# Two buffers for the split weight halves, and a second head group transposed between sequences

### What is the reference?

```python
xn = _rms_norm(x, g_norm) * (1.0 + scale) + shift      # scale, shift = split(cond @ W_emb + b_emb)
q, k, v = heads(xn @ W_qkv)
attn = softmax(einsum('bhqd,bhkd->bhqk', _rms_norm(q, g_q), _rms_norm(k, g_k)) * d ** (-0.5))
o = einsum('bhqk,bhkd->bhqd', attn, v)
y = o + o @ W_out
h = y @ down_w + down_b                                 # width 256
topi, gate = top2(softmax(y @ router_w + router_b - COST_LAMBDA * cost))
out = sum_k gate_k * expert[topi_k](h) + 0.1 * shared(h)   # gelu(gelu(h) @ w1 + b1) @ w2 + b2
return x + out @ up_w + up_b + gelu(y) @ core_w + core_b
```

### What does the change do?

- The split halves leave half_split and take two buffers in passage, the memory of the attention output's transposed parts (oT, gyT), with a store semaphore for each; ScalarE waits for a sequence's stores before it writes oT. The halves stand in steps 1, 3, 5 and so on to 13 or 15, where they stood in steps 3 to 20.
- Head group 1 of the next sequence is transposed and split between the sequences, as group 0 is; all eight first stacks are issued there. Groups 2 and 3 stay in steps 4 and 8, a little later within the step.
- At the start the first projection's last chunks, x_T(1), split_x(1) and the transposes change their order. The zero fill of y_scratch and slots_scratch moves from the start to step 14 of sequence 0 in SyncE's program, which is ahead of the loads of x for sequences 4 to 7 (step 16).

```diff
-            HALF_STEPS = [()] + [(3, 6, 9, 12, 15, 18, 20)] + [(3, 5, 8, 10, 13, 15, 18, 20)] * 2 + [(3, 6, 9, 12, 15, 18, 20)] * (NB - 5) + [()]
+            HALF_STEPS = [()] + [(1, 3, 5, 7, 9, 11, 13)] + [(1, 3, 5, 7, 9, 11, 13, 15)] * 2 + [(1, 3, 5, 7, 9, 11, 13)] * (NB - 5) + [()]
...
+            def half_buf(u):
+                return passage[:, 2 * (u % 2):2 * (u % 2) + 2, :]
+
+            def wait_halves(eng, b):
+
+                n = sum(len(steps) for steps in HALF_STEPS[:b + 1])
+                if HALF_STEPS[b]:
+                    eng.wait_ge(d_split[0], 16 * ((n + 1) // 2))
+                    eng.wait_ge(d_split[1], 16 * (n // 2))
...
+            T_STEPS = tuple(HG * (g - 1) for g in range(2, NG))
...
-                    sp.dma_start(split_dram[:, u, :, :], half_split[:].bitcast(F32)).then_inc(d_split, 16)
+                    sp.dma_start(split_dram[:, u, :, :], half_buf(u).bitcast(F32)).then_inc(d_split[u % 2], 16)
...
-                for h in range(HG):
+                for h in range(2 * HG):
                     build_stack(0, h)
                 for b in range(NB):
                     for s in range(HEADS + LAG):
-                        if s == 1:
-                            for h in range(HG, 2 * HG):
-                                build_stack(b, h)
...
+                        if b == 0 and s == HEADS - 2:
+                            fill_zeros()
                         if b == 0 and s == HEADS:
                             sp.wait_ge(v_wsplit.sem, NPART)
                             for later in range(4, NB):
                                 load_x(later)
...
                 def half_hi(u):
                     act.wait_ge(d_half[u % 2], 16 * (u // 2 + 1))
-                    if stored_before_half(u):
-                        act.wait_ge(d_split, 16 * stored_before_half(u))
-                    act.activation(half_split[:, 0, :], half_src[:, u % 2, :], ACT.Copy).then_inc(a_half, 1)
+                    if u >= 2:
+                        act.wait_ge(d_split[u % 2], 16 * (u // 2))
+                    act.activation(half_buf(u)[:, 0, :], half_src[:, u % 2, :], ACT.Copy).then_inc(a_half, 1)
...
+                x_affine(1)
                 act.wait_ge(p_const, P_VONES)
                 copy_chunk(0, 4)
-                split_hi(W_OUT_PARTS)
                 copy_chunk(0, 5)
                 T_hi(0, 0)
-                x_affine(1)
+                split_hi(W_OUT_PARTS)
+                T_hi(0, 1)
...
-                        if s % HG == 0 and s // HG + 1 < NG:
+                        if s in T_STEPS:
                             T_hi(b, s // HG + 1)
...
+                    wait_halves(act, b)
                     for i in range(2):
                         act.wait_ge(e_oT, 2 * b + i + 1)
...
+                    if b + 1 < NB:
+                        T_hi(b + 1, 1)
                     if b + 2 < NB:
                         x_affine(b + 2)
...
+                dve.wait_ge(e_qkv, 6)
+                split_x(1)
                 T_lo(0, 0)
-                split_x(1)
+                T_lo(0, 1)
...
-                        if s % HG == 1 and s // HG + 1 < NG:
-                            T_lo(b, s // HG + 1)
...
+                        if s - 1 in T_STEPS:
+                            T_lo(b, s // HG + 1)
...
+                x_T(1)
                 for n in range(4, 6):
                     for c in range(KC):
                         qkv(0, n, c)
-                x_T(1)
                 qk_T(0, 0)
                 for b in range(NB):
                     for s in range(HEADS + LAG + 1):
-                        if s % HG == 0 and s // HG + 1 < NG:
-                            qk_T(b, s // HG + 1)
                         if s < HEADS and b + 1 < NB:
                             qkv(b + 1, s // HG, s % HG)
+                        if b == 0 and s == 0:
+                            qk_T(0, 1)
+                        if s in T_STEPS:
+                            qk_T(b, s // HG + 1)
...
                     down(b)
+                    if b + 1 < NB:
+                        qk_T(b + 1, 1)
                     core(b, 0)
```

More of the change, by code:

```diff
@@ L285, in adaln_moe_program @@
             e_core, v_core, e_ghT, a_ghT, v_ghT = sem("e_core"), sem("v_core"), sem("e_ghT"), sem("a_ghT"), sem("v_ghT")
-            d_half, a_half, p_half, d_split = [sem("d_half0"), sem("d_half1")], sem("a_half"), sem("p_half"), sem("d_split")
+            d_half, a_half, p_half = [sem("d_half0"), sem("d_half1")], sem("a_half"), sem("p_half")
+            d_split, d_ght = [sem("d_split0"), sem("d_split1")], sem("d_ght")
             d_bias, p_bias = sem("d_bias"), sem("p_bias")
@@ L402, in store_ght @@
                     sp.wait_ge(v_ghT, b + 1)
-                    sp.dma_start(ght_dram[:, b, :, :], half_split[:].bitcast(F32)).then_inc(d_split, 16)
+                    sp.dma_start(ght_dram[:, b, :, :], half_split[:].bitcast(F32)).then_inc(d_ght, 16)
                 sp.wait_ge(e_ada, E_ADA)
@@ L411, in _, with fill_zeros @@
                 sp.dma_start(sb1_col[:], a["s_b1"]).then_inc(d_misc, 16)
[L412 to L415, removed]
-                for h in range(HG):
+                def fill_zeros():
+                    sp.wait_ge(p_const, P_ZEROS)
+                    sp.dma_start(y_dram.rearrange("(n p) d -> p n d", p=P),
+                                 gh_tok[:, 0, :].unsqueeze(1).to_broadcast([P, (MAXT + 1) * ST // P, L])).then_inc(d_yzero, 16)
+                    sp.dma_start(slots_dram.rearrange("(e r) d -> e r d", r=REGION)[:, 0, :], gh_tok[0:E, 0, :]).then_inc(d_yzero, 16)
+                for h in range(2 * HG):
                     build_stack(0, h)
@@ L435, in _ @@
                             sp.wait_ge(e_qkv, 6 * NB)
-                            sp.wait_ge(d_split, 16 * (NHALF + NB - 1))
+                            wait_halves(sp, NB - 2)
+                            sp.wait_ge(d_ght, 16 * (NB - 1))
                             load_gh(sp, ght_early, 0)
@@ L441, in _ @@
                     if b + 1 < NB:
-                        for h in range(HG):
+                        for h in range(2 * HG):
                             build_stack(b + 1, h)
                     store_ght(b)
-                sp.wait_ge(d_split, 16 * (NHALF + NB))
+                sp.wait_ge(d_ght, 16 * NB)
                 sp.wait_ge(d_yzero, 32)
@@ L504, in half_lo @@
                     pool.wait_ge(a_half, u + 1)
-                    pool.tensor_tensor(half_split[:, 1, :], half_src[:, u % 2, :], half_split[:, 0, :].bitcast(F32),
+                    pool.tensor_tensor(half_buf(u)[:, 1, :], half_src[:, u % 2, :], half_buf(u)[:, 0, :].bitcast(F32),
                                        ALU.subtract).then_inc(p_half, 1)
@@ L648, in _ @@
                             exp(b, s - LAG)
-                        if s % HG == 0 and s // HG + 1 < NG:
+                        if s in T_STEPS:
                             T_hi(b, s // HG + 1)
-                        if s == 2:
-                            for h in range(HG, 2 * HG):
-                                build_high(b, h)
                         if 2 * HG <= s + 2 < HEADS:
@@ L683, in _ @@
                         load_table(ACT.Exp)
+                    if b + 1 < NB:
+                        for h in range(HG):
+                            build_high(b + 1, h)
                     act.wait_ge(e_ghT, b + 1)
-                    if stored_before_ght(b):
-                        act.wait_ge(d_split, 16 * stored_before_ght(b))
+                    if b >= 1:
+                        act.wait_ge(d_ght, 16 * b)
                     else:
@@ L690, in _ @@
                     if b + 1 < NB:
-                        for h in range(HG):
+                        for h in range(HG, 2 * HG):
                             build_high(b + 1, h)
@@ L916, in _ @@
                         dve.tensor_tensor(logits[:, b * TB + t, :], down_bank[t][:, L:LE], router_bias[:], ALU.add).then_inc(v_logits, 1)
+                    if b + 1 < NB:
+                        T_lo(b + 1, 1)
                     if b == NB - 1:
```

### What does the profiler show before the change?

One profiled execution on the slowest core, in us unless ns is written; L12 is line 12 of the kernel. 1 busy time (PEld: TensorE's weight loads), 2 busy tenths in 40 slices (PEclk: granted clock), 3 DMA queues, 4 the chain that ended last, 5 costly groups with the idle time before them and its releaser, 6 DMA issues. The chain is left out here.

```text
span 865.3 us, 14627 instructions
## 1 busy us (share of the span) xinstructions
PE 754.6 (87%) x4969; PEld 665.7 (77%) x4969; DVE 509.3 (59%) x1216; ACT 357.3 (41%) x680; POOL 212.0 (24%) x216
## 2 busy tenths in 40 slices
PE   5959897897989879798898998888889689999998
PEld 1748786796877779688687787787779689999965
DVE  2848756654846655584575665563745345554686
ACT  3733653353434335244443444434344244444411
POOL 0213014214322421432243242201200110161240
PEclk9869999999989999998999999989899899999999
DMA  7983235525624742552563472456536688742143
GB/s 299 329 269 74 98 92 170 165 60 163 192 98 110 207 146 86 147 164 81 147 192 109 103 219 92 114 159 282 195 110 208 213 289 261 245 121 73 44 141 121
DMA packets 77295, 138.18 MB, mean 160 GB/s; under 512 B 11665, under 2 KB 47914, under 8 KB 74290
## 3 DMA queue, kind: packets, MB, share of 16 engines
q1 hardware_dynamic: 59282, 95.18, 34.6%
q0 software_dynamic: 6096, 28.32, 9.8%
q10 hardware_dynamic: 11856, 13.90, 5.8%
HBM read 62.37 MB, written 49.82 MB: 130 GB/s over the span
## 5 line engine op out<-in xcount | busy, mean ns | idle before, releaser
L1039 PE MATMUL ps_pv<-v_rows,att 128*128 128x96 f32 x1024 | 138.9, 280 | 30.2 <-ACT att L599 25.4
L1039 PEld LDWEIGHTS ps_pv<-v_rows,att 128*128 128x128 f32 x1024 | 130.5, 198 | 33.9 <-ACT att L599 26.9
L813 DVE TENSOR_REDUCE rowmax<-ps_s 128x2 f32<-128x512 f32 x128 | 88.2, 691 | 81.5 <-PE ps_s L991 80.8
L599 ACT ACTIVATE att<-ps_a 128x512 f32<-128x512 f32 x128 | 75.9, 594 | 110.8 <-PE ps_a L1019 110.8
L934 PE MATMUL ps_mm<-early,xt_or_ght 128*128 128x512 f32 x172 | 81.6, 475 | 21.4 <-ACT qkraw L565 13.9
L505 POOL TENSOR_TENSOR half_split<-half_src,half_split 128x512 fp32r<-128x512 f32 x44 | 56.1, 1275 | 107.0 <-ACT half_split L605 107.0
L1445 DVE CAST hid_hi<-hid_f 128x256 fp32r<-128x256 f32 x118 | 35.6, 302 | 75.2 <-ACT hid_f L1373 74.3
L494 POOL TENSOR_TENSOR sq<-qkraw 128x512 f32<-128x512 f32 x28 | 29.1, 1041 | 196.0 <-ACT qkraw L565 196.0
L1019 PE MATMUL ps_a<-stacks 100*128 100x256 f32 x256 | 59.9, 316 | 16.8 <-issue 11.4
L935 PE MATMUL ps_mm<-early,xt_or_ght 128*128 128x512 f32 x172 | 72.2, 420 | 0.0
L936 PE MATMUL ps_mm<-early,xt_or_ght 128*128 128x512 f32 x172 | 71.8, 417 | 0.0
(11 more groups left out here) (358 smaller groups left out, 1854.0 us busy)
## 6 DMA issues: line engine op xcount, KB each, us to landing
split_scratch<-half_split SPq DMA_DIRECT2D x44, 512.0 KB, 3.0
stacks<-group_T SPq DMA_DIRECT2D x256, 64.0 KB, 2.1
half_src<-in_e_w SPq DMA_DIRECT2D x40, 256.0 KB, 3.7
ring_late<-split_scratch POOLq DMA_DIRECT2D x9, 1024.0 KB, 5.6
stacks<-group_T ACTq DMA_DIRECT2D x128, 64.0 KB, 2.2
early<-split_scratch POOLq DMA_DIRECT2D x7, 1024.0 KB, 5.2
y_scratch<-gh_tok SPq DMA_DIRECT2D x1, 6400.0 KB
early<-split_scratch SPq DMA_DIRECT2D x6, 1024.0 KB, 12.7
```

The lines of the kernel that those rows point to most:

```text
L599: act.activation(att[:, h % 4, :], b_a[h % 2][:], ACT.Exp).then_inc(a_exp, 1)
L813: dve.tensor_reduce(rowmax[:, (h // HG) % 2, :, h % HG], b_s[h % 2][:].rearrange("p (t k) -> p t k", t=TB), AX.X, ALU.max).then_inc(v_max, 1)
L1039: mm = pe.matmul(b_pv[:, o:o + PVW], att[:, h % 4, k * SEQ + t * P:k * SEQ + (t + 1) * P], v_rows[:, k, h * VW:h * VW + PVW], start=k == 0 ...
```

### How fast was the old version?

| | us |
|---|---|
| median of 3 runs (lowest, highest) | 869.65 (869.47, 877.1) |
| the profiled execution, its own time | 867.1 |
| span of the profile | 865.3 |
| busy in the span: TensorE (matmul) | 754.6 (87%) |
| busy: VectorE, ScalarE, GpSimd | 509.3, 357.3, 212.0 |
| half_hi on ScalarE (L605), 44 of them: busy, idle just before | 27.8, 58.4 |
| half_lo on GpSimd (L505), 44 of them: busy, mean of one | 56.1, 1.275 |
| store of a split half: median from issue to landing | 3.0 |
| load of a half: median from issue to landing | 3.7 |
| zero fill of y_scratch: 6400 KB in one DMA, issued at | 32.5 |

### Did it help?

Run time went down by 4.1%.

The kernel takes 834.96 us (median of 4 runs, 831.24 to 840.29) where the kernel before took 869.56 us (median of 4, 866.98 to 877.1): a ratio of 0.9593, 95% interval 0.9513 to 0.9673. The profiled execution has 829.5 us of span, at a mean granted clock of 0.967, against 865.3 us and 0.949.

The account below looks back on a forecast made before the run. TensorE sets the pace with unchanged work, so only idle time and low clock can change. The terms -30 - 10 - 5 + 15 give -30 us, kept as -26 us: 844 us, range 830 to 862.

Parts of the forecast that it names:

- the waits of TensorE for ScalarE would fall by 30 of 37 us: Sequences 1 to 6: two buffers remove four fifths of TensorE's 37 us waiting for exponentials and projection copies, 30 us.
- the clock would give back 10 us: Sequences 1 to 6: low clock after each sequence's idle stretch costs about 1.7 us; six times, 10 us more gained.
- the start would give 5 us: Start: the early second head group and the fill's move let the first scores begin some 5 us sooner.
- the fill would cost 15 us: Sequence 0: x loads queue behind the 6400 KB fill; about 13 us ScalarE stall plus 2 us low clock, once.
- 4 us should be kept back: Loads of halves, 4 steps ahead of use: some removed waits return there, so -30 us becomes -26 us.

### Why the prediction came out as it did

The main cause of the measured outcome is the second buffer for the split halves. With it alone, at the old steps, the kernel took 833.96 us against 869.45 us before; with everything changed except the buffer it took 873.31 us. The whole change took 834.96 us: its other parts gained about 10 us in sequences 1 to 6, and its moved fill lost about 12 us in sequence 0.

The prediction said 844 us (830 to 862) and faster; the time lies inside the range, 9 us below the middle. Term by term:

- That the waits of TensorE for ScalarE would fall by 30 of 37 us: 37.2 us (23.3 for exponentials, 13.9 for the projection's copies) became 6.6 us, so 30.6 us. The mechanism was as described: ScalarE works in order, its copy of a half waited up to 7.2 us for the store of the one before, and the exponentials stood behind it. But the prediction took the 7.22 us as happening once in each sequence: it is the one longest wait. In the other sequences the longest is between 2.4 and 6.0 us, and all six have one of 2.4 to 3.4 us at their last half.
- That the clock would give back 10 us: it was more. The same matmul records of sequences 1 to 6 were busy 17.7 us less, as the granted clock rose from 0.95 to 1.00 there. The prediction counted six long waits at 1.7 us each; TensorE had ten of more than 2 us, each with a clock of 0.50 to 0.75 in the 3 us behind it, and ten at 1.7 us would be 17 us (an estimate). So this term was mis-sized by the count. The Trainium skill (TensorE: Matmul & The Clock Gate, part 1) says of the clock that "the default state is throttled, and activity releases the throttle"; the trace agrees: after an idle stretch a 128x512 matmul takes 0.63 us, at 1.2 GHz, and later 0.39 us, at 2.4 GHz.
- That the start would give 5 us: the first scores did come 6.2 us sooner, at 51.16 instead of 57.35 us, but ScalarE then had eight stack DMAs to issue in a row, TensorE idled 3.19 us for a copy behind them at low clock, and 2.0 us of the lead were left at the first row maxima. With the fill issued behind the loads of x, sequence 0 ended at 120.17 us against 120.72 us before: 0.6 us of the lead at its end, where the early group's transposes now stand too. This term was too large by 3 us or more.
- That the fill would cost 15 us, as the loads of x queue behind it: the cost was near, the way only in part. ScalarE waited 13.86 us for x, and with the fill issued behind the loads the kernel took 823.42 us, 11.5 us less than the changed one. The prediction laid the delay to the 21 us that 6400 KB take at 303 GB/s, and x was indeed used 21.3 us after the fill's issue; that the two agree is in part luck. The loads of x were not yet issued for most of that time: the issue of a small fill (8 KB) right behind the large one held SyncE for 14.09 us, to 96.6 us, and x was there 6.5 us after its own issue. The DMA engines moved 387 GB/s from 84 to 92 us and not 303, by which the 6400 KB alone would take 17 us (an estimate).
- The step that failed is the last: that 4 us should be kept back because removed waits return as waits for the loads of halves. ScalarE does wait 37.0 us for these loads, but in pieces of at most 3.3 us, and TensorE's waits for exponentials stayed at 3.9 us, the same as with the buffer alone, where the loads are not waited for. ScalarE is busy for 182 of 385 us there, so it has slack for such waits. Removed waits did return in another place: with the buffer alone TensorE's waits for VectorE's normalisation rose from 0.4 to 10.6 us.
- What the prediction had not counted: the new places of the halves and the early head group together, about 10 us. The kernel with the fill behind the loads of x has all these parts, and takes 823.42 us where the buffer alone takes 833.96 us. The parts do not act alone. With the early group taken back into the next sequence's first steps and the halves in their new steps the kernel took 855.25 us, 20 us more than the changed one, as a copy on ScalarE came late behind a half and four issues of stack DMAs, and TensorE idled 16.4 us in six waits for it.

Three things stay open. The 10 us go with shorter waits of TensorE for VectorE's normalisation (10.6 to 2.3 us) and ahead of the first transposed scores (8.8 to 5.1 us), but which of the moves shortens which was not isolated. The early group was not tried with the halves at their old places. And the two fills were moved only together, so how much of the 11.5 us goes with the small one's issue is not known.

### What carries over to other kernels?

Where an engine that works in order waits for a store of its own output, look at what stands behind that wait: with 58 us of such waits gone by one more buffer, TensorE's idle time for ScalarE fell from 37 to 7 us, and low clock went with it. Judge a wait by what waits behind it and not by its sum: the 37.0 us that ScalarE still waits for loads, in pieces of at most 3.3 us, added nothing to TensorE's waits for exponentials here. A large transfer that nobody needs soon should be issued behind the small ones that somebody does: its place in SyncE's program, and not its bytes, cost 11.5 us here. And look at the issuing engine's own timeline before laying such a delay to the transfer: here the next issue stood still.

### What was not expected of the hardware?

DMA issues on ScalarE's queue keep ScalarE from its next operation for as long as they take: 3.03 us for four in a row when the early group was taken back, 4.43 us for seven at the start of the changed kernel, and 526 ns at the median of the 128 of the kernel before. They don't count as busy time, so an engine that is 43% busy by the page of the profile can still be the late one.

On SyncE an issue can take far longer: that of the 8 KB fill right behind the 6400 KB one took 14.09 us in the changed kernel, 16.78 us in the kernel before and 19.20 us with both behind the loads of x. Why it takes so long was not looked into.
